# Joined four-block kernel: unrolled state-space stage, softplus without a minimum, last pass with paired lookups and five groups by rows

**Profile.** How to read it: one execution, slowest core, us unless ns; L and a number is a source line. 1 busy time by engine, 2 the same in 40 slices (tenths; PEclk the granted TensorE clock), 3 DMA queues, 4 the chain that set the end, 5 groups by cost and what they waited for, 6 DMA issues and landing times. The chain is left out here.

```text
span 5394.4 us, 113749 instructions
## 1 busy us (share of the span) xinstructions
PE 4874.3 (90%) x44359; PEld 2846.7 (53%) x44359; DVE 4465.6 (83%) x7341; ACT 2622.7 (49%) x4245; POOL 3174.8 (59%) x1659
## 2 busy tenths in 40 slices
PE   6899999999999999999999999986599999999983
PEld 3344444444444444444444444432488888888863
DVE  3989889898898989989889888984588888888864
ACT  3665656555665555656555565652133333333320
POOL 1676776767667676676766767674143444434427
PEclk9999999999999999999999999997799999999975
DMA  2222222222122221222222222222200000000001
GB/s 86 81 99 75 103 81 93 94 81 103 64 102 93 84 101 72 102 89 85 103 72 99 85 93 96 83 91 91 93 28 27 27 26 27 27 27 27 25 13 2
DMA packets 114462, 384.77 MB, mean 71 GB/s; under 512 B 29184, under 2 KB 30720, under 8 KB 81024
## 3 DMA queue, kind: packets, MB, share of 16 engines
q1 hardware_dynamic: 101600, 373.47, 19.5%
q0 software_dynamic: 9216, 0.27, 0.5%
q10 hardware_dynamic: 3104, 3.58, 0.2%
HBM read 342.92 MB, written 34.34 MB: 70 GB/s over the span
## 5 line engine op out<-in xcount | busy, mean ns | idle before, releaser
L342 POOL TENSOR_TENSOR s<-s,Cb 128x1024 f32<-128x1024 f32 x1024 | 2394.5, 2360 | 1028.8 <-DVE state L665 1017.6
L660 DVE TENSOR_TENSOR_SCAN s<-s,state,BU 128x512 f32<-128x512 f32 x2048 | 2453.0, 1261 | 357.5 <-PE BU L749 334.2
L508 ACT ACTIVATE s<-dt,ch 128x512 f32<-128x512 f32 x2048 | 1306.1, 713 | 751.1 <-PE Y L766 749.7
L766 PE MATMUL Y<-s,ident 64*64 64x512 f32 x8192 | 1015.6, 611 | 73.3 <-POOL s L342 72.0
L692 PE MATMUL PJ<-xnT,w_in 128*128 128x512 f32 x2048 | 945.9, 605 | 10.7 <-ACT dtuT L374 7.1
L749 PEld LDWEIGHTS BU<-spread,dtuT 32*128 32x128 f32 x16384 | 514.3, 189 | 566.0 <-DVE s L660 430.7
L749 PE MATMUL BU<-spread,dtuT 32*128 32x128 f32 x16384 | 613.6, 286 | 176.7 <-DVE s L660 164.0
L692 PEld LDWEIGHTS PJ<-xnT,w_in 128*128 128x128 f32 x2048 | 369.8, 190 | 481.6 <-issue 423.6
L766 PEld LDWEIGHTS Y<-s,ident 64*64 64x64 f32 x8192 | 281.1, 134 | 575.9 <-issue 540.4
L740 PE MATMUL PJ<-w_out,u 128*128 128x512 f32 x1024 | 471.7, 604 | 6.9 <-ACT xnT L378 5.4
L1112 POOL TENSOR_TENSOR x1t<-x1t,bias_b 128x512 f32<-128x512 f32 x64 | 82.9, 1295 | 397.4 <-DVE xa L1296 397.4
(11 more groups left out here) (238 smaller groups left out, 7016.1 us busy)
## 6 DMA issues: line engine op xcount, KB each, us to landing
Cb<-bc SPq DMA_DIRECT2D x256, 1024.0 KB, 4.8
res<-in_x SPq DMA_DIRECT2D x64, 256.0 KB, 4.9
x<-res SPq DMA_DIRECT2D x64, 256.0 KB, 5.3
x1t<-x SPq DMA_DIRECT2D x64, 256.0 KB, 2.6
out<-r_t SPq DMA_DIRECT2D x64, 256.0 KB, 2.0
xt<-in_x SPq DMA_DIRECT2D x31, 512.0 KB, 5.6
w_in<-in_in_w SPq DMA_DIRECT2D x8, 512.0 KB, 9.9
x_all<-in_factors SPq DMA_DIRECT2D x4, 1024.0 KB, 5.1
```

The lines of the kernel that those rows point to most:

```text
L342: nc.gpsimd.tensor_tensor(pair, pair, Cb[q % 2][:, 2 * part * T:2 * part * T + 2 * T], ALU.mult).then_inc(z_ready, 1)
L508: nc.scalar.activation(s[k % SLOTS][:, n, :], dt[p % 2][:, gi, :], ACT.Exp, scale=ch[:, 2 * p + gi, 7 + 4 * nq + n:8 + 4 * nq + n]).then_i ...
L660: nc.vector.tensor_tensor_scan(s[k % SLOTS][:, n, :], s[k % SLOTS][:, n, :], BU[:, n::4], state[:, b, k, n:n + 1], ALU.mult, ALU.add).then ...
L766: last_ = nc.tensor.matmul(Y[r][y_rows(r, gi), :], ident[rows, rows], s[(k_even + gi) % SLOTS][rows, n, :], start=False, stop=(n == 3 and ...
```

**Old kernel.**

| what | value |
|---|---|
| median of three runs | 5401.09 us |
| the profiled execution's own time | 5396.23 us |
| its span | 5394.4 us |
| PE, DVE, ACT, POOL busy | 4874.3, 4465.6, 2622.7, 3174.8 us |
| first work of the last pass on PE | 5216.02 us |
| first and last start of an indirect store | 5268.8 and 5388.2 us |

**Computes.**

```python
dt = softplus(dt @ dt_proj_w + dt_proj_b)                 # block 1, state space
dA = exp(dt[..., None] * A); dBu = (dt * u)[..., None] * Bm[:, :, None, :]
def step(s, inp):
    dA_t, dBu_t, C_t = inp
    s = dA_t * s + dBu_t
    return s, einsum('bdn,bn->bd', s, C_t)                # 1024 channels, 16 states
...
x = x + einsum('btd,rde->bte', layernorm(x), factors) / sqrt(8) + bias       # block 2
x = x + attention(layernorm(x), Wq, Wk, Wv, Wo, rms_w)    # block 3, linear, 16 heads
...
tile_idx = argmax(where(in_cluster, tile_scores, -inf))   # block 4, one of 64 tiles a token
x_slice = the 8 values of xf that belong to the token's tile
mn, mx = min and max of x_slice over all tokens of the tile
u = clip((x_slice - mn) / (mx - mn + 1e-8), 0, 1 - 1e-6)
gi = int(u * 16)
b, s = spline_bases[tile_idx, j, gi], spline_slopes[tile_idx, j, gi]
delta = (b + s * (u - gi / 16) * 16) * output_scale[tile_idx]
out = x, with delta added in the 8 places of the tile
```

**Change tried.** The state-space stage's pairs of chunks are all written out, with constant waits. Softplus was max(v, log(1 + exp(min(v, 30)))), the minimum on VectorE; it becomes max(v, 0) + log(1 + exp(-|v|)), with the absolute value taken by ScalarE from PSUM and the last step one operation of VectorE. The last pass has buffers of its own. Its one-hot tiles are turned in pairs (128 rows, two tiles), the lookups run as two products on the upper and lower 64 rows of the array, and the tile number comes out of the same product as min and max. The last five of 16 groups are not stored indirectly: their rows of out are loaded (1 MB a group), delta is spread over the 512 columns by the one-hot marks, added, and the rows are stored.

```diff
         def periods(eng, body):
 
-            for b in range(BATCH):
-                body(0, b, b, b == 0, False)
-            with eng.Fori(1, NI - 1) as i:
-                for b in range(BATCH):
-                    body(i, b, i * BATCH + b, False, False)
-            for b in range(BATCH):
-                body(NI - 1, b, (NI - 1) * BATCH + b, False, b == BATCH - 1)
+            for c in range(NCH):
+                body(c // BATCH, c % BATCH, c, c == 0, c == NCH - 1)
...
                     act.wait_ge(ring_.full, ring_.filled(use, period))
-                    nc.scalar.activation(dt[p % 2][:, gi, :], PJ[ring_.bank(use)][:], ACT.Identity,
-                                         bias=ch[:, 2 * p + gi, 6:7]).then_inc(ring_.taken["act"], 1)
-
-            def dt_exp_log(n):
-
-                act.wait_ge(dt_min, n + 1)
-                nc.scalar.activation(dts[:], dts[:], ACT.Exp)
+                    bank = PJ[ring_.bank(use)][:]
+                    bias = ch[:, 2 * p + gi, 6:7]
+                    nc.scalar.activation(dts[:, gi, :], bank, ACT.Abs, bias=bias)
+                    nc.scalar.activation(dt[p % 2][:, gi, :], bank, ACT.Identity, bias=bias
+                                         ).then_inc(ring_.taken["act"], 1)
+
+            def dt_exp_log():
+
+                act.drain()
+                nc.scalar.activation(dts[:], dts[:], ACT.Exp, scale=-1.0)
                 act.drain()
                 nc.scalar.activation(dts[:], dts[:], ACT.Ln, bias=1.0).then_inc(dt_log, 1)
...
-            def dt_floor(ring_, p, period):
-
-                s_, v = ring_.emptied((f"dt{p}", 1), period)
-                dve.wait_ge(s_, v)
-                nc.vector.tensor_scalar_min(dts[:], dt[p % 2][:], 30.0).then_inc(dt_min, 1)
-
             def dt_max(p, n):
 
                 dve.wait_ge(dt_log, n + 1)
-                nc.vector.tensor_tensor(dt[p % 2][:], dt[p % 2][:], dts[:], ALU.max).then_inc(dt_ready, 1)
+                nc.vector.scalar_tensor_tensor(dt[p % 2][:], dt[p % 2][:], 0.0, dts[:], ALU.max, ALU.add
+                                               ).then_inc(dt_ready, 1)
...
+    BY_ROWS = 5
+    SCATTERED = GROUPS - BY_ROWS
...
+        @block.sync
+        def _(sp):
+            for i in range(BY_ROWS):
+                for b in range(2):
+                    sp.dma_start(rows_of[i][:, b::2, :],
+                                 out_v[b, of_group(SCATTERED + i)].rearrange("i p d -> p i d")).then_inc(rows_loaded, 16)
+            for i in range(BY_ROWS):
+                sp.wait_ge(rows_added, i + 1)
+                for b in range(2):
+                    sp.dma_start(out_v[b, of_group(SCATTERED + i)].rearrange("i p d -> p i d"),
+                                 rows_of[i][:, b::2, :]).then_inc(rows_stored, 16)
+            sp.wait_ge(rows_stored, 32 * BY_ROWS)
...
-            for t in range(TILES):
+            for t in range(SCATTERED * N):
                 if t % N == 0:
                     pool.wait_ge(delta_ready, t // N + 1)
                 nc.gpsimd.indirect_dma_start(out_cells, bass.IndirectOffsetOnAxis(ap=rows[:, t:t + 1], axis=0),
                                              delta[:, t * DS:(t + 1) * DS], None, compute_op=ALU.add
                                              ).then_inc(scattered, 16)
-            pool.wait_ge(scattered, 16 * TILES)
+            pool.wait_ge(scattered, 16 * SCATTERED * N)
...
-            nc.scalar.copy(ident_b[:], ident[:]).then_inc(ident_ready, 1)
-            for g in range(GROUPS):
-                act.wait_ge(oh_turned, g + 1)
-                nc.scalar.copy(ohT(g * N, N), banks[g % 2][0:NTILE, :]).then_inc(ohT_ready, 1)
+            for h in range(GROUPS // 2):
+                act.wait_ge(oh_turned, h + 1)
+                nc.scalar.copy(ohT(h * N, N), banks[h % 2][:]).then_inc(ohT_ready, 1)
...
-            half = TILES // 2
-            for h in range(2):
-                nc.vector.tensor_tensor(
-                    marked[h][:].rearrange("p k (t i) -> p (k t) i", i=NTILE), oh[:, h * half:(h + 1) * half, :],
-                    buf["tile_no"][:].unsqueeze(1).to_broadcast([P, half, NTILE]), ALU.mult).then_inc(marked_ready, 1)
             dve.wait_ge(ext_full, 1)
-            nc.vector.tensor_copy(ext[:], banks[6][0:NTILE, 0:2]).then_inc(ext_ready, 1)
-            for h in range(2):
-                dve.wait_ge(marked_ready, h + 1)
-                nc.vector.tensor_reduce(idx[:, h * half:(h + 1) * half],
-                                        marked[h][:].rearrange("p k (t i) -> p (k t) i", i=NTILE), AX.X, ALU.add
-                                        ).then_inc(idx_step, 1)
-            dve.wait_ge(idx_step, 2)
-            nc.vector.tensor_tensor(rows[:], idx, buf["row_base"][:], ALU.add).then_inc(rows_ready, 1)
+            nc.vector.tensor_copy(ext[:, 0:2], banks[7][:, P:P + 2]).then_inc(ext_ready, 1)
...
-            def weigh(g, q):
-                if q == 0:
+            def weigh(g, r):
+                if r == 0:
                     dve.wait_ge(eq_ready, g + 1)
                     dve.wait_ge(looked_up, g + 1)
                 if g >= 1:
-                    dve.wait_ge(picked, 2 * (g - 1) + 1 + q)
-                nc.vector.tensor_tensor(prod[q][:], eq[g % 2][:], banks[2 * (g % 2) + 2 + q][:], ALU.mult
-                                        ).then_inc(prod_ready, 1)
-
-            def pick(g, q):
-                dve.wait_ge(prod_ready, 2 * g + 1 + q)
+                    dve.wait_ge(picked, 2 * (g - 1) + 1 + r)
+                marks = eq[g % 2][:].rearrange("p (t r c) -> p t r c", r=2, c=P)[:, :, r, :]
+                nc.vector.tensor_tensor(prod[r][:].rearrange("p (t q c) -> p t q c", q=2, c=P),
+                                        marks.unsqueeze(2).to_broadcast([P, 2, 2, P]),
+                                        banks[2 * (g % 2) + 2 + r][:].rearrange("p (t q c) -> p t q c", q=2, c=P),
+                                        ALU.mult).then_inc(prod_ready, 1)
+
+            def pick(g, r):
+                dve.wait_ge(prod_ready, 2 * g + 1 + r)
                 if g >= 2:
                     dve.wait_ge(delta_ready, g - 1)
-                nc.vector.tensor_reduce(sel[:, g % 2, q, :], cells(prod[q][:]), AX.X, ALU.add).then_inc(picked, 1)
+                nc.vector.tensor_reduce(sel[:, g % 2, r].rearrange("p t q j -> p (t q j)"),
...
+            def to_rows(g):
+                i = g - SCATTERED
+                if i >= 2:
+                    dve.wait_ge(rows_added, i - 1)
+                dve.wait_ge(delta_ready, g + 1)
+                nc.vector.tensor_tensor(od[i % 2][:].rearrange("p t (i j) -> p t i j", j=DS),
+                                        oh[:, g * N:(g + 1) * N, :].unsqueeze(3).to_broadcast([P, N, NTILE, DS]),
+                                        per_dim(of(delta, g)).unsqueeze(2).to_broadcast([P, N, NTILE, DS]), ALU.mult
+                                        ).then_inc(od_ready, 1)
+
+            def add_rows(g):
+                i = g - SCATTERED
+                dve.wait_ge(rows_loaded, 32 * BY_ROWS)
+                dve.wait_ge(od_ready, i + 1)
+                nc.vector.tensor_tensor(rows_of[i][:], rows_of[i][:], od[i % 2][:], ALU.add).then_inc(rows_added, 1)
...
+                if g > SCATTERED:
+                    to_rows(g - 1)
+                if g > SCATTERED + 1:
+                    add_rows(g - 2)
             slope(GROUPS - 1)
+            add_rows(GROUPS - 2)
             offset(GROUPS - 1)
+            to_rows(GROUPS - 1)
+            add_rows(GROUPS - 1)
...
+            for pair in range(TILES // 2):
+                for r in range(2):
+                    half = slice(NTILE * r, NTILE * r + NTILE)
+                    last_ = nc.tensor.matmul(banks[6 + r][:, 3 * pair:3 * pair + 3], ohT(pair)[half, :], ext[half, :],
+                                             start=True, stop=True, tile_position=(NTILE * r, 0))
             last_.then_inc(e_full, 1)
             for g in range(GROUPS):
                 if g >= 2:
                     pe.wait_ge(prod_ready, 2 * (g - 2) + 2)
-                for q in range(2):
-                    for t in range(N):
-                        last_ = nc.tensor.matmul(banks[2 * (g % 2) + 2 + q][:, t * P:(t + 1) * P], ohT(g * N + t),
-                                                 tab[:, q, :], start=True, stop=True)
+                    pe.sem_inc(pe_steps3, 1)
+                for n in range(2):
+                    for r in range(2):
+                        half = slice(NTILE * r, NTILE * r + NTILE)
+                        last_ = nc.tensor.matmul(banks[2 * (g % 2) + 2 + r][:, 2 * n * P:2 * n * P + 2 * P],
+                                                 ohT(2 * g + n)[half, :], tab[half].rearrange("a q c -> a (q c)"),
+                                                 start=True, stop=True, tile_position=(NTILE * r, 0))
```

More of the change, by code:

```diff
@@ L441, in _ @@
             dt_bias(ahead, 0, 0)
-            dt_exp_log(0)
+            dt_exp_log()
```

(141 more changed lines are left out.)

14 lines of the change are left out of this document (4 added, 10 removed).

**Outcome.** New time over old: 0.9866, so faster.

The changed kernel takes 5325.61 us (median of four runs, 5324.9 to 5326.65) where the kernel before, run beside it, takes 5397.97 us: a ratio of 0.9866, 95% interval 0.9854 to 0.9879, or 72 us less. The profiled execution's span went from 5394.4 to 5323.8 us, 70.6 us less.

| stretch | before | after | difference |
|---|---|---|---|
| state-space stage, to the issue of its last store of x | 3758.6 us | 3722.4 us | -36.2 us |
| set-up, to the first transpose of the second stage | 71.3 us | 73.2 us | +1.9 us |
| second stage, to the first work of the last pass | 1386.1 us | 1392.6 us | +6.5 us |
| last pass, to the end | 178.4 us | 135.6 us | -42.8 us |

What follows compares the result with a forecast made beforehand. The prediction had VectorE's scans alternating with TensorE in the state-space stage and GpSimd's indirect stores setting the last pass's end. Last pass 54, unrolling 20 and softplus 10 us off 5401 gave 5,317 us, range 5,290 to 5,345.

Steps and rivals of the forecast that it cites:

- What sets the end of the last pass: Last pass: GpSimd's 64 indirect stores, 1.88 us each and slower than the lookups feeding them, set the end.
- The start of the first store: Last pass: first indirect store earlier, 13 us from paired small products, 5 from fewer transposes and copies, less 2.
- The pace of the stores: Last pass, GpSimd: twenty indirect stores fewer at 1.88 us each save 38 us.
- The end of the row work: Last pass, VectorE: ten passes of about 2.5 us behind 16 groups of about 3.8 us, ending about when 44 indirect stores do.
- The loop: State-space stage: unrolling removes six or seven loop edges at about 3 us each, saving 20 us.
- The strongest way to the other side: Straight-line code fetches instructions anew, stalling TensorE 6 us or more a chunk, 96 us, ending about 5,415 us; slower given 0.03.
- Softplus: State-space stage: VectorE loses 64 minimum passes, 43 us, which comes through in part as 10 us saved.

**Why the time fell within the range though three terms were wrong.**

The forecast was 5,317 us with a range of 5,290 to 5,345, and the kernel takes 5325.6: 72 us saved where 84 were forecast. The main cause of the gain is twofold and measured. Writing out the loop alone saves 32.6 us (5363.5 against 5396.1). The last pass fell from 178.4 to 135.6 us of the trace, 42.8 us, because fewer indirect stores begin earlier. A second stage that became 6.5 us longer takes some of it back.

That the sum came out within 12 us of what was saved is in part luck: the stores were overrated by 13 us and softplus by 5 to 10, the loop was underrated by 13, and the second stage's loss was not foreseen.

**What sets the end of the last pass: right.** The prediction took GpSimd's chain of indirect stores as the end of the kernel. It ends the kernel before and after, and with all 64 stores indirect in the changed kernel the time is 5347.9 us, 22.3 us more.

**The start of the first store: right.** Forecast were 16 us earlier (13 from the small products on two row halves, 5 from the transposes, less 2). It is 18.3 us: 34.5 us after the last pass begins instead of 52.8. The small products fell from 27.5 to 13.8 us.

**The pace of the stores: the mis-sized term.** The prediction counted 20 stores fewer as 38 us at an unchanged 1.88 us a store. The run of stores shrank by 25.4 us, from 119.4 to 94.0. The step that failed is the unchanged pace: it priced the work on whole rows, which VectorE does in place of those 20 stores, only by its own length, and not by what it does to GpSimd. Ten operations of 2.28 us with two operands in SBUF stretched single stores from 1.54 us to as much as 4.8 and 5.4. With that work cut to 8 of 512 columns the stores run 81.4 us, with one-operand sums of the same 2.28 us 80.7, and with the DMA engines 99% busy on the rows they keep their pace. So some 13 of the 38 us went into this. Nor is it the width that VectorE writes: an operation that writes 128x512 from one operand in SBUF and one in PSUM left a store at 1.54 us, one that writes as much from two in SBUF stretched it to 1.68. "SBUF — State Buffer" of the Trainium skill, section "Who interferes with whom", has a VectorE instruction with two SBUF inputs contend with a GpSimd instruction that reads SBUF, and a reduction never; by that rule the two-operand work delays the stores and the sums do not, and both runs agree. That the issue of such a store reads SBUF (its row numbers lie there) is inferred. The same section infers that two-operand operations leave the making of descriptors alone; these indirect stores took 4.8 to 5.4 us beside them all the same, and the trace does not tell which part of a store's issue waited.

**The end of the row work: too late.** The prediction had the work on whole rows end about when the 44 indirect stores do. Its last rows had landed at 5293.4 us, and the last indirect store landed at 5319.7. A group took VectorE 3.2 us where about 3.8 were counted, and a wide operation 2.28 where 2.5 were. So there were 26 us of room on that side. Whether a sixth group by rows would have paid was not tried.

**The loop: right in direction, too small.** The prediction put the whole cost of the loop at its edges, six or seven of about 3 us, 20 us. Unrolling alone saved 32.6 us. At an edge the first scans of a chunk start about 10 us after those of the unit before, against 7.05 elsewhere, and there are five edges, 14 us in all. The other 20 us or so lie in the chunks themselves: 225.5 us inside the loop against 223.6 to 224.2 written out, twelve times. A loop that goes round twice instead of six times shows the two apart: 7.6 us saved, with its inner chunks still at 224.6 to 226.1 us. The failed step is that one edge was looked at and an ordinary chunk in the loop was not compared with one outside, though the first two chunks, outside it, take 222.6 and 223.7 us in the trace before. Whether the 1.7 us a chunk come from waits against registers or from how code in a loop is fetched was not separated. The strongest way to the other side, code written out that stalls TensorE by 6 us or more a chunk, does not show: the chunks became shorter.

**Softplus: too large.** Forecast were 10 us from 43 us of VectorE's time. Alone it saved 4.6 us, and the interval of the ratio, 0.9982 to 1.0001, includes no change. On top of the unrolled stage it is lost in the scatter: a chunk takes 223.7 us with it and 223.6 without, and the last store of x comes at 3722.4 against 3724.1 us, where kernels with the very same first stage range from 3720.7 to 3724.2. The step that failed is that VectorE's time comes through where TensorE seldom waits for VectorE. The scans of the kernel before, 1000 to 3000 us, show the wait on the other side:

```profile
L660 DVE TENSOR_TENSOR_SCAN s<-s,state,BU 128x512 f32<-128x512 f32 x1127 | 1349.9, 1261 | 181.1 <-PE BU L749 177.3 <-ACT s L508 1.8
```

VectorE waited 177.3 us in 2,000 for TensorE's product before the change, and the time taken from it became more waiting. With the loop only written out VectorE is busy for 1803.6 us from 1000 to 3000 us, with the new softplus on top for 1783.8, and the chunks are no shorter.

**What was left out.** The stretch between, whose work the diff hardly touches, became 8.4 us longer: 1.9 in the set-up, which is within its scatter, and 6.5 in the second stage. The second stage takes 1385.6 to 1386.2 us in the four kernels profiled with the old buffers and 1390.2 to 1392.9 in the four with the new ones. Eight tiles of it take 169.2 us instead of 168.4. One line of it, of the kernel before and then after:

```profile
L1371 DVE TENSOR_REDUCE xs_all<-xf 128x8 f32<-128x512 f32 x62 | 67.9, 1095 | 0.0
```

```profile
L1366 DVE TENSOR_REDUCE xs_all<-xf 128x8 f32<-128x512 f32 x62 | 71.2, 1149 | 0.0
```

The same operation takes 54 ns more a tile. That the placement of buffers in SBUF does it was not tried.

The terms add up: 36.2 saved in the state-space stage, 8.4 lost between, 42.8 saved in the last pass, 70.6 us of span.

**What to carry to other kernels.**

Before a hardware loop is priced by its edges, compare an iteration inside it with the same work outside: here the inside cost more (20 of 33 us) than the edges. When work is moved from a chain of GpSimd's indirect stores to VectorE, price it also by what it does to the stores that remain: long operations with two operands in SBUF held them up by 13 us, and reductions of the same length did not. Before time taken from an engine is counted as saved, look whether that engine waits for its partner in the same units: here it did, and 43 us of VectorE's work were worth under 5.

**What the runs showed of the hardware that was not expected.**

- An indirect store's issue on GpSimd, 1.54 us alone, took 4.8 to 5.4 us beside two-operand operations of VectorE over 128x2048, and 1.54 us beside reductions of the same 2.28 us and beside DMA engines that were 99% busy. A stretched store ended 1.4 us after the end of such an operation, also of a short one over 128x512; an operation of the same 0.68 us with one operand in SBUF and one in PSUM stretched none.
- A chunk of 32 units inside the hardware loop took about 1.7 us more than the same chunk written out (225.5 against 223.6 to 224.2), in a stage where about 7 us go by in a unit.
- The way back to a loop's start cost 2.4 to 3.4 us with one pair of chunks in it (the first scans 9.5 to 10.4 us after the last of the unit before, against 7.05), and 4.7 us with three pairs in it (11.78 us, one such way back). Behind one of them, from 1018 to 1020 us of the kernel before, the granted clock was 0.50 (1.2 GHz), and four products took 3.68 us; at the same place of the written-out kernel it was 1.00 (2.4 GHz) and they took 1.98.
- Two products on the upper and lower 64 rows of the array ran side by side: 64 of them, 128 instructions in the trace, in 13.8 us, against 27.5 us on the upper half alone, at a granted clock of 0.50 (1.2 GHz) both times.
